# Residual adds and the last scaling moved from GpSimd and ScalarE to the Vector engine in the final steps of an attention + FFN kernel

## The diff under test

Three residual adds (tiles 12 to 14) are done by the Vector engine from PSUM, after that step's clip of u; ScalarE's copy and GpSimd's add go for them. Tile 11's add by GpSimd comes one step earlier, in the last step of the main loop. The normalised y of tile 14 gets its maximum, scaling, restoring and transposes one step sooner; that of tile 15 all its phases one step later. In the last FFN stage the Vector engine scales and restores u, around its own clip. The matrix engine's first down product of a tile waits for the Vector engine's add where that took the copy's place.

```diff
-LATE_NORM = ({"y": LONE + 2, "max": LONE + 2, "y8": LONE + 2, "yq": LONE + 3, "h": LONE + 4},
-             {"y": LONE + 4, "max": LONE + 4, "y8": LONE + 4, "yq": LONE + 5, "h": LONE + 6})
+LATE_NORM = ({"y": LONE + 2, "max": LONE + 1, "y8": LONE + 1, "yq": LONE + 2, "h": LONE + 3},
+             {"y": LONE + 5, "max": LONE + 5, "y8": LONE + 5, "yq": LONE + 6, "h": LONE + 7})
...
             def scale_u(s):
-                if v is not None:
+                if v is not None and v < STEPS - 1:
...
             def restore_u(s):
-                if v is not None:
+                if v is not None and v < STEPS - 1:
...
-                if s < LONE - 1:
-                    add_down(stage(s, LAG_DOWN + 1))
+                add_down(stage(s, LAG_DOWN + 1))
...
-                add_down(stage(s, LAG_DOWN + 2))
...
             for s in range(LONE, LAST):
                 attended(s)
                 silu_gate(s)
-                if s < LONE + 4:
-                    normalise(s)
+                normalise(s)
                 copy_h(s)
                 copy_u(s)
-                if s >= LONE + 4:
-                    normalise(s)
-                copy_down(s)
...
+            def add_residual(s):
+                v = stage(s, LAG_DOWN + 1)
+                if v is not None and v % NB == NB - 1:
+                    xt = xr[:, v // NB // NC, v // NB % NC]
+                    dve.wait_ge(down_done, v + 1)
+                    dve.wait_ge(out_done, v // NB)
+                    ve.scalar_tensor_tensor(xt, down_ps, DOWN_SCALE, xt, ALU.mult, ALU.add).then_inc(out_done, 1)
...
             for s in range(LONE, LAST):
                 uses = extra_uses(s)
-                v = stage(s, LAG_DOWN + 1)
-                if v == STEPS - 1:
-                    ...
                 max_u(s)
                 normalise_heads(uses[0])
                 scales_u(s)
                 normalise_heads(uses[1])
                 multiply_silu(s)
                 clip_y(s)
+                last = stage(s, LAG_FFN + 1) == STEPS - 1
+                if last:
+                    ve.tensor_tensor(blocks(u8), blocks(u[(STEPS - 1) % 2]), spread(u_inv[:, :]), ALU.mult, saturate=False).then_inc(u8_done, 1)
                 clip_u(s)
+                if last:
+                    ve.tensor_tensor(blocks(uq), blocks(u8c), spread(u_exp[(STEPS - 1) % 2][:, :]), ALU.mult).then_inc(uq_done, 1)
+                add_residual(s)
                 second_stats_rows(s)
...
                     if blk == 0:
-                        pe.wait_ge(down_copied, v // NB)
+                        by_vector = v - 1 + LAG_DOWN + 1 >= LONE
+                        pe.wait_ge(out_done if by_vector else down_copied, v // NB)
```

More of the change, by code:

```diff
@@ L388, in build, with blocks, spread @@
         f_read = {use: n + 1 for n, use in enumerate(f_order)}
+        def blocks(t):
+            return t.rearrange("p (n o) -> p n o", o=BLK)
+        def spread(t):
+            n = t.shape[-1]
+            return t.rearrange("p (n o) -> p n o", o=1).broadcast_to([P, n, BLK])
         block = stack.enter_context(nc.Block())
@@ L1023, in _ @@
                 uses = extra_uses(s)
-                v = stage(s, LAG_DOWN + 1)
-                if v == STEPS - 1:
-                    dve.wait_ge(down_done, v + 1)
-                    ve.scalar_tensor_tensor(xr[:, v // NB // NC, v // NB % NC], down_ps, DOWN_SCALE,
-                                            xr[:, v // NB // NC, v // NB % NC], ALU.mult, ALU.add).then_inc(out_done, 1)
                 max_u(s)
@@ L1034, in _ @@
                 clip_y(s)
-                clip_u(s)
+                last = stage(s, LAG_FFN + 1) == STEPS - 1
+                if last:
+                    dve.wait_ge(u_inved, STEPS)
+                    dve.wait_ge(u8c_done, STEPS - 1)
+                    ve.tensor_tensor(blocks(u8), blocks(u[(STEPS - 1) % 2]), spread(u_inv[:, :]), ALU.mult, saturate=False).then_inc(u8_done, 1)
+                clip_u(s)
+                if last:
+                    dve.wait_ge(u8c_done, STEPS)
+                    dve.wait_ge(u_kept, STEPS - LONE + LAG_FFN + 1)
+                    dve.wait_ge(u_transposed, STEPS - 1)
+                    ve.tensor_tensor(blocks(uq), blocks(u8c), spread(u_exp[(STEPS - 1) % 2][:, :]), ALU.mult).then_inc(uq_done, 1)
+                add_residual(s)
                 second_stats_rows(s)
```

## The program it belongs to

```python
x = x + xattn(layernorm(x), ctx, ctx)
y = layernorm(x)
gate, up = mx_linear(y, w_gate), mx_linear(y, w_up)      # y rounded in blocks of 32
x = x + mx_linear(silu(gate) * up, w_down)               # u = silu(gate) * up rounded in blocks of 32
```

## Where the time went without the edit

| what | value |
|---|---|
| time, median of 3 runs | 564.96 us (563.89 to 566.97) |
| the profiled execution | 564.83 us, span 562.9 us |
| busy: PE / Vector / ScalarE / GpSimd | 464.6 / 492.9 / 364.9 / 341.7 us |
| GpSimd scaling of u (L478), restoring of u (L507), one | 1.05 us, 1.05 us |
| Vector, in the last steps: u (L958), maximum (L779), clip (L870), one | 0.69, 0.69, 0.43 us |
| Vector, residual of the last tile from PSUM (L1027) | 0.69 us |
| GpSimd residual add (L522), share of the chain of waits from 500 us to the end | 4.8% |

### Profiler output for the unedited kernel

How to read it: one execution, slowest core, us unless ns; L and a number is a source line. 1 busy time by engine, 2 the same in 40 slices (tenths; PEclk the granted TensorE clock), 3 DMA queues, 4 the chain that set the end, 5 groups by cost and what they waited for, 6 DMA issues and landing times.

```text
span 562.9 us, 10648 instructions
## 1 busy us (share of the span) xinstructions
PE 464.6 (83%) x3360; PEld 238.5 (42%) x3360; DVE 492.9 (88%) x980; ACT 364.9 (65%) x668; POOL 341.7 (61%) x396
## 2 busy tenths in 40 slices
PE   0425556676878999999999999999999999898795
PEld 0213333233333554555455555545554554443341
DVE  5999999999884999999999999999999998777763
ACT  7646626675866777786868687765766667674332
POOL 6888665665551356556655654565557555658874
PEclk9999555868896999999999999999999999999998
DMA  6498759491756091557169332905460500000000
GB/s 233 151 187 236 164 130 167 139 167 41 72 95 96 16 152 41 76 55 132 40 76 92 95 59 35 158 6 76 48 58 13 68 22 3 20 2 19 20 20 37
DMA packets 62263, 46.70 MB, mean 83 GB/s; under 512 B 4096, under 2 KB 52992, under 8 KB 62208
## 3 DMA queue, kind: packets, MB, share of 16 engines
q1 hardware_dynamic: 54800, 32.52, 37.8%
q10 hardware_dynamic: 7408, 13.50, 8.5%
HBM read 33.55 MB, written 12.06 MB: 81 GB/s over the span
## 4 chain that ended last, share of the span: by engine, by line
PE 30%; DVE 23%; issue 20%; POOL 15%; ACT 4%; DMA 2%; POOLq 0%; DVEq 0%; ACTq 0%
DVE nm L803 7%; POOL ffn L507 5%; PE wabs L1150 5%; PE wabs L1221 4%; PE scores L1089 4%; PE scores L1070 4%; PE up_ps L1207 4%; PE gate_ps L1172 3%; DVE ffn L856 3%; POOL ffn L478 3%; DMA xr<-in_L_ffn_w_up 2%; DVE ffn L848 2%; DVE wmax L779 2%; POOL ffn L486 2%; PE abank L1150 2%
## 5 line engine op out<-in xcount | busy, mean ns | idle before, releaser
L803 DVE TENSOR_REDUCE nm<-scores 128x2 f32<-128x512 f32 x256 | 173.4, 681 | 15.1 <-PE scores L1070 14.5
L604 ACT ACTIVATE pt<-scores 128x512 f32<-128x512 f32 x256 | 151.7, 598 | 44.9 <-PE scores L1089 43.0
L1070 PE MATMUL scores<-kT,qT 96*128 96x256 bf16 x512 | 106.1, 294 | 22.4 <-ACT pt L604 16.5
L478 POOL TENSOR_TENSOR ffn<-ffn,u_inv 128x512 fp8e4<-128x512 f32 x64 | 67.3, 1052 | 77.7 <-DVE u_inv L789 77.5
L1089 PE MATMUL scores<-qT,kT 99*128 99x512 bf16 x256 | 101.0, 398 | 3.6 <-DVE nm L803 3.5
L507 POOL TENSOR_TENSOR ffn<-ffn,u_exp 128x512 bf16<-128x512 fp8e4 x64 | 67.0, 1047 | 29.2 <-DVE ffn L870 27.0
L1070 PEld LDWEIGHTS scores<-kT,qT 96*128 96x128 bf16 x512 | 48.8, 103 | 76.4 <-ACT pt L604 29.1
L1221 PE MATMUL wabs<-wT,ffn 128*128 128x512 bf16 x256 | 67.6, 387 | 2.1 <-ACT ffn L674 2.1
L1207 PE MATMUL up_ps<-wT,ffn 128*128 128x512 bf16 x256 | 66.6, 383 | 1.5 <-DVE ffn L958 1.5
L1172 PE MATMUL gate_ps<-wT,ffn 128*128 128x512 bf16 x256 | 65.7, 378 | 0.0
L1150 PE MATMUL wabs<-pt,va 128*32 128x256 f32 x880 | 60.0, 390 | 4.0 <-ACT ffn L674 2.0
(11 more groups left out here) (93 smaller groups left out, 821.2 us busy)
## 6 DMA issues: line engine op xcount, KB each, us to landing
qT<-q_scratch SPq DMA_DIRECT2D x96, 128.0 KB, 5.8
q_scratch<-qTs SPq DMA_DIRECT2D x8, 960.0 KB, 5.8
xr<-in_x SPq DMA_DIRECT2D x8, 512.0 KB, 6.2
out<-xr SPq DMA_DIRECT2D x16, 256.0 KB, 2.3
xr<-in_L_ffn_w_gate ACTq DMA_DIRECT2D x6, 512.0 KB, 4.3
kT<-q_scratch SPq DMA_DIRECT2D x48, 64.0 KB, 6.0
xr<-in_L_ffn_w_up ACTq DMA_DIRECT2D x5, 512.0 KB, 4.7
xr<-in_L_ffn_w_down ACTq DMA_DIRECT2D x5, 512.0 KB, 5.7
```

The lines of the kernel that those rows point to most:

```text
L478: gp.tensor_tensor(blocks(u8), blocks(u[v % 2]), spread(u_inv[:, :]), ALU.mult, saturate=False).then_inc(u8_done, 1)
L604: sc.activation(pt[g % 2][:, tc, hp * 512:hp * 512 + 512], s_bank["exp", 4 * g + n][:, :], ACT.Exp, scale=float(D) ** -0.5).then_inc(exp_d ...
L803: ve.tensor_reduce(nm[:, b % 2, c, h:h + 2], scores, AX.X, ALU.max, negate=True).then_inc(max_done, 1)
L1070: last = te.matmul(s_bank["max", 4 * g + n][:, j * S:j * S + S], qT[b % 2][0:KROWS, G * kv + 2 * hp + j, c * P:c * P + P], kT[b % 3][0:KRO ...
```

## Forecast, written ahead of the run

It took the last steps as bound by a loop: GpSimd scales u, the Vector engine clips, GpSimd restores. Gains of 1.2 + 1.3 + 1.1 = 3.6 us, taken as 3.4, gave 561.6 us, range 559.9 to 563.6.

## Timing with the edit

Faster: a run takes 1.1% less time than it did.

The changed kernel takes 559.49 us (median of 6 runs, 558.99 to 560.33) against 565.9 us for the kernel before in the same comparison (median of 6, 563.89 to 567.93): a ratio of 0.9886, 95% interval 0.9864 to 0.9908, so 1.1% or 6.4 us faster. The forecast was 561.6 us with a range from 559.9 to 563.6: the direction was right, the gain was nearly twice the 3.4 us forecast.

The account below looks back on a forecast made before the run.

Parts of the forecast that it names:

- Tile 11's add moved ahead into idle time of GpSimd: First residual add, 1.23 us on GpSimd, moves into a step where GpSimd idles beside the exponentials: 1.2 us gained.
- Two adds moved to the Vector engine: Two GpSimd adds of 1.27 us each become Vector engine adds of 0.69 us: 0.65 us gained each, 1.3 in all.
- the third one's place there: The last add, gone from before the last scaling, costs 0.6 us on the Vector engine four u stages earlier.
- The last add out of the last stage, and the last scaling on the Vector engine: Last stage: Vector engine scales, clips and restores to 554.9 us, the preceding down product ends last at 555.11: 1.7 us gained.
- Y's order: y's maximum a step sooner spreads GpSimd's work but takes none away: counted as nothing.
- The clock: Last product, 1.89 us instead of 1.04: a shorter gap may return part of 0.85 us, products elsewhere may absorb as much.
- The strongest way to the other side: Slower, about 567 us, if the busy Vector engine met adds, y's scales and stretched clips, and matrix clock dropped; slower: 0.04.

## Review

### Why the prediction was right in direction and too small

The main cause of the gain is that four residual adds of about 1.25 us left GpSimd's place on the loop scale, clip, restore. With the adds alone changed the kernel took 560.37 us instead of 565.06, and its tail, from the start of the final loop to the last add, fell from 55.89 to 52.04 us: 3.85 of the 6.16 us that the whole change takes from the tail. Of these 3.85 us the adds' own part is 1.18 + 0.38 + 1.20 = 2.76 us; 1.10 us is the matrix engine's clock, which in the middle of the tail came back with them; that much it gave when products that nothing reads were added to the kernel before and nothing else was changed.

Step by step, with the measured size of each term:

- **Tile 11's add moved ahead into idle time of GpSimd, forecast 1.2 us.** Right: 1.18 us, from the stretch between the table load and the second block's scaling (8.78 to 7.60 us).
- **Two adds moved to the Vector engine, forecast 1.3 us, less 0.6 us for the third one's place there, so 0.7 us.** The mechanism was right, the size was not. With the clock's part taken out (the kernel before with filler products, which nothing reads and which held the clock up, against the kernel with the adds alone changed) the middle stretch, from the second block's scaling to the last but one, fell from 35.81 to 35.43 us, 0.38 us. From one scaling of u to the next, taking tile 13's add off GpSimd gave 1.21 us and putting it on the Vector engine cost 0.59 us, and tile 14's cost 0.59 us there, all as forecast. The steps around tile 12's add gave only 0.36 us, where 0.65 was forecast. In the chain of waits of the kernel before that add stands with 0.04 us, followed by 1.14 us for which the view names no cause; only tile 13's stands with its full 1.27 us. Part of its gain was given back: with the adds alone the next tile's first down product waited about 0.7 us for the Vector engine's add, where before it did not wait, and GpSimd waited 1.17 us for the inverse of tile 15's y, before only 0.54 us. That the first wait led to the second was not tried by itself.
- **The last add out of the last stage, and the last scaling on the Vector engine, forecast 1.7 us together.** Right: 1.20 us from the add (3.82 to 2.62 us between the last two scalings) and 0.6 us from the Vector engine's scaling and restoring. The three operations took 0.69 + 0.43 + 0.69 us, and the preceding down product ended last, as forecast.
- **Y's order, "I count nothing".** This step failed. It takes no work from GpSimd, but it takes away a wait: with everything but y's order changed the tail was 0.80 us longer, because ScalarE normalised tile 15's y only behind its copy of the transposed u, and GpSimd idled 1.18 us for the inverse. The wait was in the trace of before too, as 0.54 us, and was overlooked. The edit moves tile 14's y, tile 15's y and ScalarE's place for it at once; these were not tried apart.
- **The clock, taken as at most part of 0.85 us and cancelled against losses elsewhere.** This step failed, and was the larger miss. In the kernel before the granted clock fell from 2.4 to 1.2 GHz twice in the tail, at the last product and behind tile 15's y, in both traces taken. Holding it up with filler products, and changing nothing else, shortened the tail of the kernel before by 1.94 us: 1.10 us in the middle and 0.84 us at the end. The changed kernel shows no fall in its tail, in the one trace taken. The fall in the middle stands in the trace of before as an up product of 1.86 us and a down product of 1.91 us where others took 1.03; only the one at the end was read.

Timeline of the kernel before, with the wait for y, a long clip and the two slow products:

```profile
526.42 1.05 POOL L486 TENSOR_TENSOR ffn<-ffn,y_inv 128x512 fp8e4<-128x512 f32 x1 [0.54 <-DVE y_inv L789]
...
529.92 1.25 DVE L870 TENSOR_SCALAR ffn<-ffn 128x512 fp8e4<-128x512 fp8e4 x1 [0.94 <-POOL ffn L478]
...
533.45 1.86 PE L1207 MATMUL up_ps<-wT,ffn 128*128 128x512 bf16 x4
...
535.11 1.91 PE L1221 MATMUL wabs<-wT,ffn 128*128 128x512 bf16 x4
```

The clip was overlooked as well. It took 1.25 us, on the chain of waits, while GpSimd restored tile 15's y; with the adds moved, or with y's order changed, the clip of that u took 0.41 us. It may be part of what these two gave; how much was not tried by itself.

The terms sum to 1.18 + 0.38 + 1.82 + 0.80 + 1.94 = 6.12 us, against 6.16 us measured in the tail. What the forecast priced came to 3.38 us of its 3.6; what it counted as nothing, y's order and the clock, gave 2.74 us. The terms are taken in one order: the clock in the middle came back with the adds alone, and with y's order alone too, so its 1.10 us stands in the measured gain of either and counts once.

The Trainium skill, in "TensorE: Matmul & The Clock Gate", Part 1, says of the clock that "the default state is throttled, and activity releases the throttle". The runs agree: with nothing but unread products added in the idle stretches, the granted clock stayed at 1.00 through the tail, where it fell to 0.50 without them.

The strongest way to the other side, a Vector engine that meets adds, y's scales and stretched clips in one step, did not come about. The adds stand in other steps than y's maxima and clips, and GpSimd waited 0.57 to 0.58 us behind each of them in the changed kernel, no more; no clip of u behind an add took over 0.43 us.

### What to carry to other kernels

Where two engines hand a tile back and forth with no slack, an unrelated operation on one of them can cost nearly its full length (here 1.18 to 1.21 us of about 1.25, for three of four adds), and moving it to the other that one's length less its slack (here 0.59 us of 0.69). Before a gap on such a loop is priced, look at what the matrix engine does right behind it: here products at half clock gave the gaps a second price of 1.94 us, about a third of the whole gain. And a change that only reorders may still take a wait away; look for idle time in the trace at the operation that it reorders. Here an idle time of 0.54 us stood where y's order alone gave 0.60 us without the clock, and one of 1.18 us where it gave 0.80 us.

### What the runs showed of the hardware that was not expected

Not every idle stretch lowers the clock. In the kernel before the matrix engine worked for only 0.13 of the 2 us from 514 to 516 us, less than the 0.50 us from 530 to 532, and the clock stayed at 2.4 GHz:

```profile
514.00:516.00 2.00, 0.13 (x1) 1.00 0.35 131
516.00:518.00 2.00, 1.93 (x12) 1.00 0.00 0
```

With all but the last stage changed the last product kept 1.04 us, with the adds alone it took 1.89 us, although both waited 0.49 us before the last transposes and 0.69 us before that product. Nor is the fall tied to one instruction: in the middle of the tail of the kernel before it came behind a gate product at full speed in one trace, and within that gate product in the other. What decides it is left open, and each edited kernel was traced once; the runs show only that the fall follows some idle stretches, and that in the kernel with these stretches filled it did not come.
